# Issuing the six filter-run loads between the moves of a Hyena-style ViT block, and spreading them later on ScalarE

## The diff under test

The loads of the runs were issued together, ahead of all moves. They now go out one each in front of the moves of pairs 0 to 5, in the same queue. The wait for the filters in DRAM stands once ahead of the loop. The spreading points are other ones: before (1, 0), (1, 2), (1, 4), (2, 0), (2, 2), (2, 4); after as in the diff.

```diff
-        BLOCKS_AT = {(1 + n // 3, n % 3 * 2): [n] for n in range(ORDERS * GROUPS)}
+        BLOCKS_AT = {at_: [n] for n, at_ in enumerate([(2, 2), (2, 4), (3, 0), (3, 4), (4, 0), (4, 1)])}
...
-        def strips(queue, i):
-
-            queue.wait_ge(filt_saved, 16 * 3)
-            for g in range(GROUPS):
-                src = bass.AP(scratch.tensor, (i * (D + 1) + g * DG + 1) * PITCH - (POS - SEQ), [[1, POS], [1, STRIP]])
-                queue.dma_start(strip[i][g * POS:(g + 1) * POS, :], src).then_inc(toep_in[i], 16)
+        def strip_in(queue, n):
+
+            i, g = divmod(n, GROUPS)
+            src = bass.AP(scratch.tensor, (i * (D + 1) + g * DG + 1) * PITCH - (POS - SEQ), [[1, POS], [1, STRIP]])
+            queue.dma_start(strip[i][g * POS:(g + 1) * POS, :], src).then_inc(toep_in[i], 16)
...
-            for i in range(ORDERS):
-                strips(sp, i)
+            sp.wait_ge(filt_saved, 16 * 3)
             for p in range(len(PAIRS)):
+                if p < ORDERS * GROUPS:
+                    strip_in(sp, p)
                 move(sp, p, PARTS[:len(PARTS) - POOL_PARTS.get(p, 0)], moved[p % 4])
```

## The program it belongs to

```python
h = tok(x)                                   # [64, 37, 192]
u = layernorm(h)
z = short_conv(u @ W_lin.T + b_lin) + conv_b # 576 channels, 3 taps
xs, v = [z[:, :192], z[:, 192:384]], z[:, 384:] + u.T
f = h_param * (exp(alphas * t) + win_b)
f = f / sum(abs(f), axis=channels)
for i in range(2):
    v = v + softmax(xs[i], axis=channels) * (causal_conv(f[i], v) + v * Bmat[i])
h = h + v.T + v.T @ W_out.T + b_out
h = h + fast_feedforward_tree(layernorm(h))  # 21 nodes, depth 11
```

## The kernel as it stood

| | |
|---|---|
| time, median of 3 (lowest to highest) | 275.37 us (274.6 to 276.0) |
| the profiled execution: time | 273.22 us |
| its span | 271.1 us |
| PE busy | 238.7 us (88%) |
| DVE busy | 169.2 us (62%) |
| ACT busy | 90.4 us (33%) |
| POOL busy | 57.5 us (21%) |
| share of the chain that ended last: PE / DMA / DVE / ACT / SyncE's queue | 61 / 12 / 12 / 6 / 5% |
| long convolutions (L896) begin in the chain | 154.80 us |

### Its profile

How to read it: one execution, slowest core, us unless ns; L and a number is a source line. 1 busy time by engine, 2 the same in 40 slices (tenths; PEclk the granted TensorE clock), 3 DMA queues, 4 the chain that set the end, 5 groups by cost and what they waited for, 6 DMA issues and landing times.

```text
span 271.1 us, 3557 instructions
## 1 busy us (share of the span) xinstructions
PE 238.7 (88%) x1190; PEld 187.7 (69%) x1190; DVE 169.2 (62%) x426; ACT 90.4 (33%) x252; POOL 57.5 (21%) x82
## 2 busy tenths in 40 slices
PE   7897995779999999788596699999998999998755
PEld 4796772657677674346342399999995889987644
DVE  3375575156678587778940066777774787795943
ACT  1001234028668734547420000000002656842610
POOL 8021001002252345544360000000000111111610
PEclk9999999599999999999769755555555999999968
DMA  6977787573425111122342100000000000000224
GB/s 218 335 209 194 172 224 169 182 181 126 135 75 166 54 63 59 54 75 73 106 120 93 57 0 0 2 0 0 1 2 0 0 0 2 0 2 1 80 83 137
DMA packets 15568, 23.40 MB, mean 86 GB/s; under 512 B 2662, under 2 KB 11850, under 8 KB 15310
## 3 DMA queue, kind: packets, MB, share of 16 engines
q1 hardware_dynamic: 12942, 17.21, 21.4%
q10 hardware_dynamic: 2016, 5.16, 7.1%
q0 software_dynamic: 592, 0.81, 1.0%
HBM read 14.93 MB, written 2.15 MB: 63 GB/s over the span
## 4 chain that ended last, share of the span: by engine, by line
PE 61%; DMA 12%; DVE 12%; ACT 6%; SPq 5%; issue 3%; POOL 0%; DVEq 0%; ACTq 0%
PE bank L896 18%; PE bank L791 13%; DMA xbuf<-in_xT 11%; PE bank L822 10%; SPq L303 4%; PE bank L919 3%; DVE toep L548 3%; PE bank L920 2%; PE bank L911 2%; PE bank L956 2%; DVE zc L583 2%; PE bank L931 2%; PE bank L930 2%; PE bank L803 2%; PE bank L836 2%
## 5 line engine op out<-in xcount | busy, mean ns | idle before, releaser
L791 PE MATMUL bank<-wproj_sb,xbuf 128*120 128x192 f32 x264 | 49.4, 342 | 7.0 <-DMA xbuf<-in_xT 6.6
L791 PEld LDWEIGHTS bank<-wproj_sb,xbuf 128*120 128x120 f32 x264 | 45.0, 191 | 11.5 <-DMA xbuf<-in_xT 7.9
L896 PEld LDWEIGHTS bank<-X,toep 120*120 120x120 f32 x256 | 49.7, 311 | 2.4 <-DMA X<-xbuf 2.4
L896 PE MATMUL bank<-X,toep 120*120 120x64 f32 x256 | 49.9, 386 | 1.1 <-DMA X<-xbuf 1.1
L507 ACT COPY xbuf<-bank 64x120 f32<-64x120 f32 x66 | 16.6, 253 | 76.9 <-PE bank L911 75.7
L583 DVE SCALAR_TENSOR_TENSOR zc<-bank,convw_sb,zc 128x432 f32<-128x432 f32 (+3 forms) x30 | 18.8, 627 | 26.6 <-ACT zc L447 26.5
L548 DVE TENSOR_TENSOR zc<-bank,X 120x512 f32<-120x512 f32 x16 | 16.3, 1019 | 29.6 <-PE bank L896 29.6
L447 ACT ACTIVATE zc<-bank,convw_sb 128x444 f32<-128x444 f32 (+3 forms) x30 | 20.7, 699 | 36.0 <-PE bank L822 35.8
L385 POOL TENSOR_SCALAR vareps<-mv 120x4 f32<-120x4 f32 (+1 forms) x12 | 2.9, 244 | 127.8 <-DVE mv L564 127.8
L404 POOL TENSOR_SCALAR stage<-stage,rsum 120x192 f32<-120x192 f32 x24 | 18.1, 767 | 49.2 <-DVE rsum L600 49.2
L822 PE MATMUL bank<-uTA,wlinA_sb 128*128 128x444 f32 (+3 forms) x60 | 27.6, 541 | 0.7 <-ACT uTB L430 0.7
(11 more groups left out here) (86 smaller groups left out, 333.5 us busy)
## 6 DMA issues: line engine op xcount, KB each, us to landing
xbuf<-in_xT ACTq DMA_DIRECT2D x14, 360.0 KB, 4.1
X<-stage SPq DMA_DIRECT2D x66, 60.0 KB
xbuf<-in_xT SPq DMA_DIRECT2D x8, 360.0 KB, 4.2
toep<-filter_rows SPq DMA_DIRECT2D x3, 793.8 KB
X<-filter_rows SPq DMA_DIRECT2D x3, 793.8 KB
out_rows<-h SPq DMA_DIRECT2D x11, 180.0 KB, 2.1
X<-xbuf SPq DMA_DIRECT2D x23, 60.0 KB
wproj_sb<-in_wproj SPq DMA_DIRECT2D x2, 288.0 KB, 4.4
```

Of the source, the lines that this page charges most:

```text
L791: ins = mm(tok_bank(t)[0:ROWS, 0:D], xbuf[:, t % BATCH, c * ROWS:(c + 1) * ROWS], wproj_sb[:, c, :], start=(c == 0), stop=(c == KCH - 1))
L896: ins = mm(bank[[0, 1, 4, 5][n % 4]][0:ROWS, j * IMAGES:(j + 1) * IMAGES], toep[i][:, d, :], X3[:, 0:IMAGES, ORDERS, d], start=True, stop= ...
```

## Measured

Slower: a run takes 7.3% more time than it did.

The changed kernel took 295.39 us (median of 4, lowest 295.07), the kernel before 275.0 us (median of 4, 274.6 to 276.0): ratio 1.0732, 95% interval 1.069 to 1.0773, slower. Executions of one program were granted different clocks: over all runs, the kernel before took 272.5 to 278.3 us at a mean clock of 0.84 to 0.86 and 259.4 to 263.6 us at 0.92 to 0.94, so times are compared at like clocks, and one execution of the changed kernel, 369.18 us at 0.55, is left out of the ratio. The profiled execution took 295.07 us with a span of 292.7 us, 21.6 us more than before.

What follows compares the result with a forecast made beforehand. The prediction took ScalarE's stalls for loads behind moves to bound the kernel: 9.6 us freed, all but some 2 us lost at the first stall, then a worse second; long convolutions about 11.5 us later, giving 286.5 us, range 280 to 292.

Steps and rivals of the forecast that it cites:

- the direction: Whole kernel: slower, chance 0.88, against 0.08 for faster and 0.04 for within 0.5%.
- The gain ahead of the waits: Between 40 and 63 us, without the runs beside the x loads: about 9.6 us free, 6.2 TensorE idling and 3.4 clock.
- The mechanism and both places of the waits: ScalarE waits for loads behind moves: about 8 us at its first spreading, then from about 108 us at (3, 4).
- the seventh pair's moves at 135.5 us: SyncE's queue: the seventh pair's gates near 135.5 us, where its moves started at 124.2 before; long convolutions about 11.5 us later.
- A run's landing: Loads behind moves: 813 kB at about 200 GB/s plus latency, 5 us; issued at 76.5 and 114.7, landing near 82 and 120.
- Only some 2 us of gain remain: After ScalarE's first stall of about 8 us, only some 2 us of the 9.6 us gain are left.
- The fifth pair's gates: Ahead of the second stall: gates at 107 us, 109.0 before less 2; the run behind that pair's moves goes out at 114.7.
- nothing behind them would change: From the long convolutions on: these start about 11.5 us later, and nothing behind them changes.

## Review

### Why the direction was right and the size too small

**The main cause.** The change placed two of ScalarE's spreadings behind loads which stand in SyncE's queue behind moves, and in the traces ScalarE does nothing past a spreading that waits: the exponentials behind it stand still too. The moves wait for gates that these exponentials feed. ScalarE waited 12.3 us for the run that was issued behind the second pair's moves and 15.0 us for the one behind the fifth pair's. Of these 27.3 us, 3.4 and 7.1 passed before the run had been issued, and 8.9 and 7.9 between its issue and the start of its reader. With the first three runs issued ahead of all moves the kernel took 285.8 us instead of 295.4; with the last three issued together with the third, behind the second pair's moves, 279.9 us; with three ahead and the others each two pairs earlier, 273.6 us against 274.9 for the kernel before. With the two waits gone, then, all of the loss of 20.4 us is gone, and the rest of the change costs nothing together. The first two of these times are single executions; the traces agree with them: the seventh pair's moves start 10.1 and 15.0 us earlier than in the changed kernel.

Both waits also hang on what a spreading waits for: all three loads of its order. The first one to wait spreads the run that was issued at 26.98 us, and stood still for the third run, issued at 76.86 us; the second spreads the run issued at 100.07 us and stood still for the one issued at 121.65. A wait for each run by itself was not tried.

**The gain ahead of the waits was right.** The prediction put 9.6 us on taking the runs out of the way of the x loads: 6.2 us of TensorE's idling and 3.4 us of clock. Between 40 and 63 us TensorE went from 16.8 to 23 us busy at a granted clock of 1.00 (2.4 GHz) throughout, and the fourth tile's gates came at 69.5 instead of 78.6 us, 9.1 us earlier. The 3.4 us count the low clock over idle time as well. In the trace of before, TensorE was busy 3.14 us from 48 to 52 us at 0.50 and 3.89 us from 52 to 56 us at 0.71; an estimate from the busy time alone is 2.7 us, and with the 6.2 that makes 8.9. The gain comes from the loads and not from the later spreading points: with the points moved and the loads left as they were, the fourth tile's gates came at 79.8 us.

**The mechanism and both places of the waits were right.** Both waits were foretold for the first spreadings of each order, at (2, 2) and (3, 4), and the run for the first went out at 76.86 us where 76.5 was predicted. Another account, that the later spreading points alone cost the time, fell: with the points moved and the loads left together ahead, the kernel took 279.08 us against 274.85, so 4.2 of 20.4 us.

**What failed was the size, in two terms.** The prediction had the seventh pair's moves at 135.5 us, and with them the end 11.5 us later; they started at 146.0.

1. A run's landing. The prediction divided 813 kB by the 200 GB/s of a stretch in which many transfers ran side by side, and put a run's landing 5.5 and 5.3 us behind its issue. The two runs took 8.9 us (76.86 to 85.72) and 7.9 us (121.65 to 129.57) to their readers. That is 3.4 and 2.6 us, together 6.0 of the 10.5 missing. In the first case nothing was issued behind the run before it had landed, in the second the sixth pair's moves were; and with three more runs right behind it the first took 8.1 us. So it wasn't traffic behind it that made it long; what the moves in front of it cost was not tried. In the first case rows came ten at a time, and the last row came alone at 84 to 85 us. Neither 80 half rows (waits of 12.0 and 16.2 us, 294.7 us in all) nor 32 and 8 rows in two transfers (15.6 and 14.9 us, 299.1 us in all) made both waits shorter, so what sets it stays open.
2. "Only some 2 us of gain remain" after the first wait. The fifth pair's gates were put at 107 us and came at 113.4, so 6.4 us late. The landing gives 3.4 of these. Another 1.1 us is in the prediction's own sum: from 73.3 to 82 us is a wait of 8.7 us, which leaves 0.9 of the 9.6 and not 2. The gain was 0.5 us smaller than predicted, the run was issued 0.4 us later, and ScalarE came to it 0.1 us later. The last 1.3 us lie behind the wait: from the fourth tile's gates to the fifth pair's, the delay against before grew by 13.6 us, and the wait was 12.3. TensorE did not work ahead while ScalarE stood. It stopped from 77.91 to 89.05 us at a transpose that needed the exponentials of the tile two before. Its granted clock was 0.97 in the microsecond from 82 and 0.50 (1.2 GHz) in the next, and the twelve embedding matmuls behind the wait took 3.52 us instead of 2.14.

TensorE's row around the first wait, from the chain of waits of the changed kernel (start us, us, what; "issue" is here the time in which it waited for ScalarE's exponentials):

```profile
77.71 0.20 PE bank L840
77.91 11.14 issue
89.05 0.86 PE bank L836 x3
89.91 0.21 PE bank L839
90.13 0.29 PE bank L840
90.42 3.52 PE bank L791 x12
```

The remaining 1.4 us are small: from the fifth pair's gates to the issue of the last run it took 8.2 us, not 7.7, and from the landing of that run to the moves of the seventh pair it took 16.4 us, not 15.5. The end then followed the moves: 21.8 us later moves, 21.5 us later long convolutions, 21.6 us more span. That nothing behind them would change was right.

### What to carry to other kernels

When a load is placed behind other transfers in one queue, write down what those transfers wait for, and ask whether the reader of the load is what feeds that wait: here each load had to wait for a pair's gates plus 7.3 to 8.2 us of issuing, and its reader stood still for 12 and 15 us. Place a load by the time of its first reader less its measured landing (8 to 9 us for 0.8 MB here), not by bytes over the rate of a crowded stretch. And where one semaphore stands for several loads, the first reader's time is what the last of them has to meet. Moving loads out of a crowded stretch did give back 9 us, but such a gain counts only as far as the next reader's wait lets it through.

### What the runs showed of the hardware that was not expected

- A load of 40 rows of 20320 B took 7.9 to 8.9 us from issue to its reader, an estimate of 92 to 103 GB/s from its 813 kB, where stretches with many transfers moved 200 GB/s and more. With three such loads right behind it in the queue it took 8.1 us, and then 1.33 MB moved in that time (164 GB/s).
- Its rows ended ten at a time (203 kB in the microsecond from 82 us), and the last one alone, 1 to 2 us behind the others.
- Splitting such a load into transfers of 32 and 8 rows was no help and made the first wait 3.3 us longer.
